# Routing interleaved with layer normalization, and a sigmoid for the top-2 softmax

### What does this kernel compute?

```python
xn = layernorm(x)
u  = xn @ Wi.T + bi;  sp = xn @ Ws.T + bs
state = tanh(state @ A.T + u_t @ B.T) + sp_t;  y_t = state @ C.T   # scan over tokens
attn = y @ Wo.T + bo

logits = xn @ router_weight                      # 8 experts
top_vals, top_idx = top_k(logits, 2)
scores = softmax(top_vals)
w = zeros(T, 8);  w[t, top_idx] = scores
gate, up = split(xn @ gate_up_proj + bias);  gate = min(gate, 7);  up = clip(up, -7, 7)
act = (up + 1) * gate * sigmoid(1.702 * gate)
out = einsum(w, act @ down_proj + down_bias)
x = x + attn + out
```

### Which lines change?

The router's first two parts move into the normalization loop, which becomes two columns longer: in column c, the logits of tile c-4 and the search for the two largest of tile c-5. The softmax of two values is written as a sigmoid of their difference. The loop only keeps the difference and two 0/1 masks for each tile. Behind the loop, one sigmoid serves all 16 tiles; three VectorE operations a tile then build the weights, each tile is transposed, and after every fourth tile the broadcast for expert 0 follows, in another PSUM bank (`pb[3]`), with no `pump` between. The exponential is gone, as are the per-tile sum, reciprocal and scaling.

```diff
+        rsg = ... [128, 4, NMC], F32;  eqmb, eq2b = ... [128, NMC, 8], BF16
@@ emitR1
                         if dc == 0:
+                            lwl.append(("s_sc", xn_ready[tc]))
                             if mc == 0:
-                                lwl.append(("s_ve", ve_xn_all0))
-                                lwl.append(("s_sc", sc_xn_all0))
                                 lwl.extend(lc_wait)
@@ emitR2
-                    v4 = ve(... e.reduce_max(m1, lg, AX), wait=vwl)
-                    ve(... e.tensor_scalar_mul(nm1, m1, -1.0), wait=[("s_ve", v4)])
-                    ve(... e.tensor_scalar(eq, lg, m1, None, ALU.is_equal))
-                    ve(... e.scalar_tensor_tensor(eq, eq, -1e30, lg, ALU.mult, ALU.add))
-                    vm2 = ve(... e.reduce_max(m2, eq, AX))
-                    v6 = ve(... e.tensor_scalar(eq, lg, m2, None, ALU.is_ge), ...)
-                    s5 = sc(... e.activation(lg, lg, ACT.Exp, bias=nm1), ...)
-                    v7 = ve(... e.tensor_mul(lg, eq, lg), wait=[("s_sc", s5)])
-                    v8 = ve(... e.reduce_sum(ssum2, lg, AX))
-                    v9 = ve(... e.reciprocal(sinv, ssum2), wait=[("s_ve", v8)])
-                    r_s6[rpar] = sc(... e.activation(wt, lg, ACT.Identity, scale=sinv), ...)
+                    v4 = ve(... e.reduce_max(m1, lg, AX), wait=[("s_sc", r_mm[mc])])
+                    ve(... e.tensor_scalar(eqm, lg, m1, None, ALU.is_equal))
+                    ve(... e.scalar_tensor_tensor(msk, eqm, -1e30, lg, ALU.mult, ALU.add))
+                    vm2 = ve(... e.reduce_max(m2, msk, AX))
+                    ve(... e.tensor_scalar(eq2, lg, m2, None, ALU.is_ge))
+                    r_v7[rpar] = ve(... e.tensor_sub(d12, m1, m2))
@@ loop
-                for col in range(NTCR + 3):
+                for col in range(NTCR + 5):
                     ...
                     if 2 <= col < NTCR + 2:
                         emitC(col - 2)
+                        xn_ready[col - 2] = cnt["s_sc"]
                     ... emit_usp as before ...
+                        if 5 <= col < NMC + 5:
+                            emitR2(col - 5)
+                        if 4 <= col < NMC + 4:
+                            emitR1(col - 4)
+                s_sig = sc(... e.activation(wmaxb, rsg[:, 0, :], ACT.Sigmoid), ...)
+                ve(... e.tensor_scalar(nwb, wmaxb, -1.0, 1.0, ALU.mult, ALU.add), ...)
+                v_df = ve(... e.tensor_scalar(difb, wmaxb, 2.0, -1.0, ALU.mult, ALU.add))
+                for mc in range(NMC):
+                    vwl = [("s_ve", v_df)] if mc < 2 else [("s_te", r_t6[rpar])]
+                    ve(... e.tensor_scalar(wt, eq2b[:, mc, :], rsg[:, 2, mc:mc + 1], None, ALU.mult), wait=vwl)
+                    ve(... e.tensor_scalar(tmp8, eqmb[:, mc, :], rsg[:, 3, mc:mc + 1], None, ALU.mult))
+                    wt_done[rpar] = ve(... e.tensor_add(wt, wt, tmp8))
                     ... transpose and copy into w_fmb as in emitR3 before ...
+                    if mc % 4 == 3:
+                        ... broadcast matmul of token group mc // 4 into pb[3], copy into wbc ...
-                for col in range(NMC + 2):
-                    if col >= 2: emitR3(col - 2)
-                    if 1 <= col <= NMC: emitR2(col - 1)
-                    if col < NMC: emitR1(col)
-                for stt in range(NST):
-                    ... broadcast matmul into pb[4 + stt % 2], copy into wbc ...
-                    pump(2)
```

More of the change, by code:

```diff
@@ L121, in build_nc @@
         wtm = _es.enter_context(nc.sbuf_tensor("wtm", [128, 2, 8], F32))
+        rsg = _es.enter_context(nc.sbuf_tensor("rsg", [128, 4, NMC], F32))
+        eqmb = _es.enter_context(nc.sbuf_tensor("eqmb", [128, NMC, 8], BF16))
+        eq2b = _es.enter_context(nc.sbuf_tensor("eq2b", [128, NMC, 8], BF16))
         wgu = _es.enter_context(nc.sbuf_tensor("wgu", [128, 4, NDC, 128], BF16))
@@ L522, in build_nc @@
                 usp_xn = {}
-                for col in range(NTCR + 3):
[L524 to L543, removed]
+                xn_ready = {}
                 r_mm = {}
-                r_s6 = {}
                 r_t6 = {}
@@ L578, in emitR2 @@
                     lg = lgb[:, rpar]
[L579 to L584, removed]
-                    v4 = ve(lambda e, m1=m1, lg=lg: e.reduce_max(m1, lg, AX),
-                            wait=vwl)
@@ L587, in emitR2 @@
[L587 to L614, removed]
+                    m1 = rt[:, rpar, 0:1]
+                    m2 = rt[:, rpar, 2:3]
@@ new lines, in emitR2 @@
+                    msk = rt[:, rpar, 5:13]
+                    eqm = eqmb[:, mc, :]
+                    eq2 = eq2b[:, mc, :]
+                    d12 = rsg[:, 0, mc:mc + 1]
+                    v4 = ve(lambda e, m1=m1, lg=lg: e.reduce_max(m1, lg, AX),
+                            wait=[("s_sc", r_mm[mc])])
+                    ve(lambda e, eqm=eqm, lg=lg, m1=m1:
+                       e.tensor_scalar(eqm, lg, m1, None, ALU.is_equal))
+                    ve(lambda e, msk=msk, eqm=eqm, lg=lg:
+                       e.scalar_tensor_tensor(msk, eqm, -1e30, lg, ALU.mult, ALU.add))
@@ new lines, in emitR2 @@
+                    vm2 = ve(lambda e, m2=m2, msk=msk: e.reduce_max(m2, msk, AX))
+                    ve(lambda e, eq2=eq2, lg=lg, m2=m2:
+                       e.tensor_scalar(eq2, lg, m2, None, ALU.is_ge))
+                    r_v7[rpar] = ve(lambda e, d12=d12, m1=m1, m2=m2:
+                                    e.tensor_sub(d12, m1, m2))
+                for col in range(NTCR + 5):
+                    if col < NTCR:
+                        emitLoad(col)
+                        emitA(col)
+                    if 1 <= col <= NTCR:
+                        emitB(col - 1)
+                    if 2 <= col < NTCR + 2:
+                        emitC(col - 2)
+                        xn_ready[col - 2] = cnt["s_sc"]
+                    if not ntc_run:
+                        t5r = (col - 6) // 4
+                        if 0 <= t5r <= 3 and (col - 6) % 4 == 0:
+                            usp_xn[t5r] = cnt["s_sc"]
+                            emit_usp(t5r)
+                        if col == NTCR + 2:
+                            usp_xn[4] = cnt["s_sc"]
+                            emit_usp(4)
+                        if 5 <= col < NMC + 5:
+                            emitR2(col - 5)
+                        if 4 <= col < NMC + 4:
+                            emitR1(col - 4)
@@ new lines, in build_nc @@
+                ve_xn_all = cnt["s_ve"]
+                if PH < 0: raise _Done()
+                wmaxb = rsg[:, 1, :]
+                nwb = rsg[:, 2, :]
+                difb = rsg[:, 3, :]
+                s_sig = sc(lambda e, wmaxb=wmaxb:
+                           e.activation(wmaxb, rsg[:, 0, :], ACT.Sigmoid),
+                           wait=[("s_ve", cnt["s_ve"])])
+                ve(lambda e, nwb=nwb, wmaxb=wmaxb:
+                   e.tensor_scalar(nwb, wmaxb, -1.0, 1.0, ALU.mult, ALU.add),
+                   wait=[("s_sc", s_sig)])
@@ L615, in emitR3 @@
+                v_df = ve(lambda e, difb=difb, wmaxb=wmaxb:
+                          e.tensor_scalar(difb, wmaxb, 2.0, -1.0, ALU.mult, ALU.add))
+                wt_done = {}
+                bc0_ev = {}
+                for mc in range(NMC):
                     rpar = mc % 2
                     wt = wtm[:, rpar]
+                    tmp8 = rt[:, rpar, 5:13]
+                    vwl = [("s_ve", v_df)] if mc < 2 else [("s_te", r_t6[rpar])]
+                    ve(lambda e, wt=wt, mc=mc:
+                       e.tensor_scalar(wt, eq2b[:, mc, :], rsg[:, 2, mc:mc + 1],
+                                       None, ALU.mult), wait=vwl)
+                    ve(lambda e, tmp8=tmp8, mc=mc:
+                       e.tensor_scalar(tmp8, eqmb[:, mc, :], rsg[:, 3, mc:mc + 1],
+                                       None, ALU.mult))
+                    wt_done[rpar] = ve(lambda e, wt=wt, tmp8=tmp8:
+                                       e.tensor_add(wt, wt, tmp8))
@@ L617, in emitR3 @@
                     tbank = pb[5]
-                    t6w = [("s_sc", r_s6[rpar])]
+                    t6w = [("s_ve", wt_done[rpar])]
                     if mc >= 1:
@@ L627, in emitR3 @@
                         wait=[("s_te", t6)])
+                    if mc % 4 == 3:
+                        stt = mc // 4
+                        bk = pb[3]
+                        bwl = [("s_sc", cnt["s_sc"])]
+                        if stt == 0:
+                            bwl.extend(lc_wait)
+                        else:
+                            bwl.append(("s_sc", bc0_ev[stt - 1]))
+                        m_ = te(lambda e, bk=bk, stt=stt:
+                                e.matmul(bk[:, 0:STW], ssel[:, 0:128],
+                                         w_fmb[:, stt * STW:(stt + 1) * STW],
+                                         start=True, stop=True),
+                                wait=bwl)
```

(4 more changed lines are left out.)

### What did one profiled run look like?

How to read it: one execution, slowest core, us unless ns; L and a number is a source line. 1 busy time by engine, 2 the same in 40 slices (tenths; PEclk the granted TensorE clock), 3 DMA queues, 4 the chain that set the end, 5 groups by cost and what they waited for, 6 DMA issues and landing times.

```text
span 1703.4 us, 25995 instructions; the slowest of 8 cores (1694.6 to 1703.4 us)
## 1 busy us (share of the span) xinstructions
PE 1489.5 (87%) x6944; PEld 672.9 (40%) x6998; DVE 899.2 (53%) x2131; ACT 571.2 (34%) x1045; POOL 120.2 (7%) x230
## 2 busy tenths in 40 slices
PE   1441599989999999999999999999999999999974
PEld 0220244423444444444444444444444444444432
DVE  4433366662366536653665366536653665366543
ACT  3432233452155215521552155215521552055200
POOL 2000000000000000000000000000000000000011
PEclk9765699967999999999999999999999999999995
DMA  5400012101122222222222222222222222222058
GB/s 139 111 26 1 1 26 32 30 15 17 33 38 38 39 37 38 38 44 32 36 40 39 37 36 33 44 38 38 38 39 37 35 41 38 38 32 43 14 101 220
DMA packets 36315, 74.67 MB, mean 44 GB/s; under 512 B 4864, under 2 KB 4864, under 8 KB 36176
## 3 DMA queue, kind: packets, MB, share of 16 engines
q0 software_dynamic: 31424, 55.71, 21.2%
q1 hardware_dynamic: 4752, 17.30, 2.9%
HBM read 120.10 MB, written 8.39 MB: 75 GB/s over the span
## 4 chain that ended last, share of the span: by engine, by line
PE 81%; DVE 5%; DMA 5%; ACT 4%; issue 3%; DVEq 0%; ACTq 0%; POOL 0%; another core or an unknown queue 0%; POOLq 0%; SPq 0%
PE pb L284 26%; PE pb L865 25%; PE pb L274 24%; DMA xres<-xm 1%; DMA y<-otm 1%; DVE etu L310 1%; PE pb L740 1%; PE pb L735 1%; ACT et L323 1%; PE pb L478 1%; DVE acc L881 1%; PE pb L692 1%; PE pb L490 1%; DVE otm L799 1%; DVE etg L315 1%
## 5 line engine op out<-in xcount | busy, mean ns | idle before, releaser
L274 PE MATMUL pb<-xn_fm,wgu 128*128 128x512 bf16 x2048 | 498.1, 384 | 0.6
L284 PE MATMUL pb<-xn_fm,wgu 128*128 128x512 bf16 x2048 | 491.4, 380 | 0.0
L865 PE MATMUL pb<-act_w,wdb_ 128*128 128x512 bf16 x2000 | 447.0, 383 | 9.8 <-DVE acc L881 6.0
L881 DVE TENSOR_TENSOR acc<-acc,pb 128x512 bf16<-128x512 bf16 x256 | 176.0, 687 | 277.4 <-PE pb L865 275.5
L865 PEld LDWEIGHTS pb<-act_w,wdb_ 128*128 128x128 bf16 x2048 | 201.3, 99 | 254.1 <-issue 18.4
L274 PEld LDWEIGHTS pb<-xn_fm,wgu 128*128 128x128 bf16 x2048 | 198.2, 99 | 240.4 <-issue 19.0
L284 PEld LDWEIGHTS pb<-xn_fm,wgu 128*128 128x128 bf16 x2048 | 197.5, 98 | 230.5 <-issue 4.4
L304 ACT CAST etu<-pb 128x512 bf16<-128x512 f32 x224 | 131.4, 587 | 255.2 <-PE pb L284 255.2
L323 ACT ACTIVATE et<-etg 128x512 bf16<-128x512 bf16 x256 | 161.1, 629 | 64.6 <-DVE etg L315 30.9
L302 ACT CAST etg<-pb 128x512 bf16<-128x512 f32 x224 | 131.4, 587 | 93.2 <-PE pb L274 92.5
L838 ACT CAST wbc<-pb 128x512 bf16<-128x512 f32 x28 | 16.4, 586 | 396.0 <-PE pb L832 393.7
(11 more groups left out here) (105 smaller groups left out, 555.9 us busy)
## 6 DMA issues: line engine op xcount, KB each, us to landing
wgu<-Wg POOLq DMA_DIRECT2D x64, 256.0 KB, 3.5
wgu<-Wu POOLq DMA_DIRECT2D x64, 256.0 KB, 3.5
wdb_<-Wd POOLq DMA_DIRECT2D x64, 256.0 KB, 3.8
xln<-xm SPq DMA_DIRECT2D x16, 512.0 KB, 3.9
y<-otm SPq DMA_DIRECT2D x16, 512.0 KB, 5.7
xres<-xm POOLq DMA_DIRECT2D x16, 256.0 KB, 6.5
xln<-xw SPq DMA_DIRECT2D x1, 512.0 KB, 3.6
sWiT<-WiT POOLq DMA_DIRECT2D x1, 256.0 KB, 4.6
```

The lines of the kernel that those rows point to most:

```text
L274: e.matmul(bg_[:, 0:STW], wgu[:, 2 * par, dc, :], rhs, start=(dc == 0), stop=(dc == NDC - 1)),
L284: e.matmul(bu2[:, 0:STW], wgu[:, 2 * par + 1, dc, :], rhs, start=(dc == 0), stop=(dc == NDC - 1)),
L865: e.matmul(bk[:, 0:STW], wdb_[:, par, ic, :], act_w[:, ic, stt * STW:(stt + 1) * STW], start=(ic == 0), stop=(ic == NDC - 1), skip_group_c ...
L881: e.tensor_add(acc[:, fc, stt * STW:(stt + 1) * STW], acc[:, fc, stt * STW:(stt + 1) * STW], bk[:, 0:STW]),
```

### What were the times without the change?

| | us |
|---|---|
| time, median of 3 runs | 1700.73 (1698.66 to 1701.8) |
| profiled execution, its own time | 1704.99 |
| its span on the slowest core | 1703.4 |
| PE busy | 1489.5 (87%) |
| DVE busy | 899.2 (53%) |
| ACT busy | 571.2 (34%) |

### Faster or slower?

Change in run time: -1.8%.

The changed kernel takes 1671.29 us (median; 1670.29 to 1672.25). The ratio to the kernel before, measured beside it at 1702.21 us, is 0.9821 with a 95% interval of 0.981 to 0.9833: it is faster by 30.5 us (1702.2 x 0.0179), clear of the interval, though by less than 2%. Executions in which the cores of one die showed a lower granted clock took 1819 us or more, and the ratios leave them out.

The account below looks back on a forecast made before the run. TensorE was taken to bound the expert stages, left alone, and a latency chain the router stage, where nothing is full. 68 - 25 - 6 - 16 gave about 20 us saved: 1681 us, range 1668 to 1697 us.

Parts of the forecast that it names:

- early wait: Normalization loop: first logits hold up the loop until the last constant lands, two columns earlier than before, at most 7 us.
- strongest counter-case: Normalization loop: each column pays the whole round trip, 4.2 us and not 1.6, giving 1722 us; chance of slower 0.07.
- 68 us of the old chain disappear: Router stage, first logits to first weight broadcast: the change takes this latency chain of 16 tiles away, 68 us.
- 25 us for the loop: Normalization loop: cost coming back from six small VectorE operations a tile, with waits and partial ScalarE overlap, 25 us.
- input waits: Normalization loop: some of the 8 us that reductions wait for input transfers disappears, as slower columns give transfers more time.
- price of a column: Normalization loop: six VectorE operations moved in, about 0.3 us each with the gap, add 1.8 us a tile.
- 6 us for the two extra columns and the sigmoid: Two added loop columns and the one sigmoid: cost coming back, about 6 us.
- 16 for the weights: Building the weights: three VectorE operations a tile, 1 us, set the pace, 16 us.
- The broadcasts with the moved matmuls about balance: Broadcasts and recurrence: expert matmuls from between the broadcasts move into the recurrence and run faster later, so about no net cost.

### Why was the prediction right?

The prediction said 1681 us, within 1668 to 1697, and faster by some 20 us; the kernel takes 1671.29 us, faster by 30.5. Way and mechanism were right, and the size was a third too small.

**The main cause: the router stopped being a chain in which one tile at a time went back and forth between engines.** Before, a tile took 4.02 us from its first search instruction to the next tile's, though VectorE worked for only 1.6 us of it: exponential and scaling on ScalarE stood between its operations, and ScalarE copied the next logits only behind them. With the sigmoid of the difference, VectorE does its six search operations without leaving the engine. In a kernel with the rewrite alone, the search in a loop of its own behind the normalization, a tile of it took 1.81 us and the kernel 21.0 us less than before. Some 3 us of these are the moved expert matmuls (below), which that kernel has too, so that the rewrite is worth about 18 us of the 30.5. The pace of a tile says the same: 4.02 us became 1.81 for the search and 1.09 for the weights (17.5 us for 16 tiles, 147.88 to 165.36), and 16 x 1.12 is 18 us. VectorE still does nine operations a tile (six in the search, three for the weights); it was the handing over that went, not the count.

**Moving the router under the normalization is the smaller part, and pays only with the rewrite.** Between the rewrite alone (ratio 0.9877) and the whole change (0.9821) lie 9.5 us; with the early wait described below removed (0.9791) it would be 14.6. With the old softmax moved into the normalization loop and nothing rewritten, the kernel took 28.1 us more than before: the loop grew by 88 us, 9 us of router stayed behind it, and 68 us went. That is the prediction's strongest counter-case in kind (each loop column pays the whole round trip, 1722 us); it held, at 1731 us, for the old chain, though not for its reason alone: of the 88 us, 32 are 25 table loads of 1283 ns, as square root and exponential took turns. The Trainium skill, page "ScalarE: Activation LUTs", section "Table sets: the hidden batching unit", says to batch activations by table set and not by function; by this rule the trace agrees. The whole change has two loads in the first 300 us, one ahead of the loop and one for the sigmoid, and the tanh of the recurrence needed none; the kernel before has three.

**68 us of the old chain disappear: right.** It ran from the first logits at 122.32 us to the first broadcast at 190.45 us. In the changed kernel the first broadcast runs at 152.12 us, 11.1 us behind the loop (141.0); what came back is priced in the next terms.

**25 us for the loop: too much; 19.2 measured.** The 25 was a judgement: 16 tiles at 1.8 us make 29, up to 7 were to be added for the early wait, and up to 8 taken off for input waits, with some overlap on ScalarE. The price of a column was right: 5.52 us against 3.70, 1.82 us for the search, forecast as 1.8 (1.6 in its counter-case). But only 14 of 16 tiles finish inside the loop (14 x 1.82 = 25.5 us), and with the 5.2 us of the early wait (48.02 - 42.80) that would be 30.7, so 11.5 us hide. The waits of the loop show where most do: VectorE stood waiting for the matmuls of the recurrence's inputs, and does the search of a column while TensorE and ScalarE work toward them. Before (24 to 122 us) and then after (24 to 140 us), engine, line and what it waited for, us in total, times, longest:

```profile
DVE Dt L517 <- PE pb L506: 27.5, 4, 10.9
...
DVE Dt L511 <- PE pb L506: 16.0, 1, 16.0
```

```profile
PE pb L546 <- DMA sdm<-dmask: 19.5, 1, 19.5
DVE Dt L520 <- PE pb L509: 17.9, 3, 9.2
...
DVE stat L430 <- ACT stat L423: 14.0, 1, 14.0
```

The first wait of the loop is the one for the constants (16.0 us before; after, it stands in the 14.0 and in 5.6 us more ahead of the first `Dt`). Without it, these waits fell from 27.5 to 19.3 us (17.9 and a last one of 1.4), each of the four by 1.4 to 3.1 us. From 24 us on the reductions' wait for input tiles fell from 5.1 to 3.5 us. Together that is 9.8 of the 11.5 us; the rest stays open. The prediction had counted on the input waits and on some overlap of ScalarE's work, and not on the waits for TensorE, where most of it was.

**The early wait for the constants, at most 7 us: right, 5.4.** The first logits now wait for the last constant two columns too early. With them waiting for the router's weights alone, the first tanh came 5.4 us sooner and the ratio was 0.9791.

**6 us for the two extra columns and the sigmoid, 16 for the weights: right.** From the end of the normalization to the first transpose it is 6.9 us. From there to the last weight written it is 17.5 us, with three of the four broadcasts in between, and to the first matmul of the recurrence 21.0 us (168.88 - 147.88).

**"The broadcasts with the moved matmuls about balance": wrong by some 3 us.** The expert matmuls that stood between the old broadcasts held up the recurrence by more than they cost inside it. Putting such a tile back ahead of the recurrence cost 6.4 us at its start. 3.8 us came back by its end, most of it because the last tile's work on VectorE no longer delayed the add behind the recurrence. That is 2.5 us net in the trace (3.2 by the ratios). Part of the price is a wait that the prediction didn't name: before, the recurrence's first matmul stood 2.61 us until ScalarE had ended the sigmoid of the tile put ahead of it, which needed a table load first:

```profile
199.83 1.28 ACT L323 ACT_TABLE_LOAD   x1 [1.70 <-DVE etg L315]
...
201.89 0.38 PE L679 MATMUL pb<-Dt,sI 128*128 128x64 bf16 x2 [2.61 <-ACT et L323]
```

With the tile put back into the changed kernel, whose one sigmoid had already loaded the table, the same wait was 1.33 us: 1.28 us less, the length of the load.

Together: 20 forecast, and 6 from the loop and 3 from the moved matmuls beyond it make 29 of the 30.5 us. The last us or so was not traced, and is less than what the cores of one execution differ by.

### What carries over to other kernels?

A stage of many small operations is priced by the time from tile to tile, not by busy time: where a tile crosses engines several times and each engine runs in program order, take crossings out first, and batch what needs the other engine into one instruction for all tiles. Only then move the stage under another one. A loop that looks full by its pace may still have waits, in which the moved work hides; and work that moves into a loop takes its waits along, so each should name the one load that it needs.

### What did the runs show of the hardware?

In the rows here a switch of ScalarE's table cost 1.28 us on the chain and no more. In the kernel with the old softmax in the loop, VectorE's result was ready at 160.04 us, the load ran from 160.13 to 161.41, and the exponential began at 161.42. Where the kernel before needed no load, the exponential followed its VectorE operation by the same 0.10 us (178.98 to 179.08). The square root's load in the same loop began 0.13 us behind ScalarE's previous instruction (164.70 to 164.83), and the square root 0.01 us behind the load (166.11 to 166.12). The Trainium skill, page "ScalarE: Activation LUTs", section "What ACT_TABLE_LOAD costs", gives 1283 ns for the load, which the trace shows, and about 2.66 us for every switch to another set, with a drain of about 1380 ns. The rows differ from that: they show 1.28 us and no drain, and the measurement decides.
